# A fused two-layer transformer block: the weighing of a group's eight heads as one event instead of two

### What does this kernel compute?

```python
# L0_attn_b (POS), 16 heads of 8
scores = (einsum('bhid,bhjd->bhij', Q, K) + einsum('bhid,ijd->bhij', Q, rel_emb)) / sqrt(d)
attn = softmax(scores); out = einsum('bhij,bhjd->bhid', attn, V)
# L1_attn_a (FULL), 16 heads of 4, no mask, the left half of the features
energy = einsum('nqhd,nkhd->nqkh', q, k)
att = softmax(energy / scale, axis=2); out = einsum('nqkh,nkhd->nqhd', att, v)
...
x = x + L0_attn_a(ln(x)); x = x + L0_ffn(ln(x)); x = x + L0_attn_b(ln(x)); x = x + L0_ffn(ln(x))
x = x + L1_attn_a(ln(x)); x = x + L1_ffn(ln(x)); x = x + L1_attn_b(ln(x)); x = x + L1_ffn(ln(x))
```

### What does the change do?

The table of the places of weigh and renorm changes for POS and FULL. In POS the two weigh events of a group (one, at steps 3 and 4 behind the group's last unit) become one event for both sets of four heads at step 3, and renorm comes at step 4 instead of 5. In FULL the first set was weighed 3 steps behind the group's second unit and the second set 3 steps behind the last; now both are weighed in one event 3 steps behind the last unit. The count of multiplications is the same; per group there is one filling of a bank and one copy of 128x256 instead of two of 128x128. WINDOW had this form already and is as before.

```diff
 WEIGHING = (
-    (POS, 3, 3, "weigh", (0,)), (POS, 4, 3, "weigh", (1,)), (POS, 5, 3, "renorm"),
-    (FULL, 3, 1, "weigh", (0,)), (FULL, 3, 3, "weigh", (1,)), (FULL, 4, 3, "renorm"),
+    (POS, 3, 3, "weigh", (0, 1)), (POS, 4, 3, "renorm"),
+    (FULL, 3, 3, "weigh", (0, 1)), (FULL, 4, 3, "renorm"),
     (WINDOW, 3, 1, "weigh", (0, 1)), (WINDOW, 4, 1, "renorm"),
 )
```

### Where does the old version spend its time?

One profiled execution on the slowest core, in us unless ns is written; L12 is line 12 of the kernel. 1 busy time (PEld: TensorE's weight loads), 2 busy tenths in 40 slices (PEclk: granted clock), 3 DMA queues, 4 the chain that ended last, 5 costly groups with the idle time before them and its releaser, 6 DMA issues.

```text
span 405.9 us, 9802 instructions; the slowest of 8 cores (402.3 to 405.9 us)
## 1 busy us (share of the span) xinstructions
PE 319.8 (79%) x4102; PEld 265.0 (65%) x4102; DVE 237.8 (59%) x632; ACT 157.1 (39%) x380; POOL 37.4 (9%) x37
## 2 busy tenths in 40 slices
PE   0938788399999999897772999888786559997866
PEld 0626677389999988785561777676565356775655
DVE  4294455246544556464343888889256637986536
ACT  2513332014433334344120466656464202545660
POOL 7070000009620400000000000000000000000000
PEclk9977996779999999997896699999999588999998
DMA  7700027660503100001202000000000186000000
GB/s 165 274 1 2 1 62 163 166 157 2 107 2 87 21 2 2 2 2 27 54 0 63 18 3 2 2 2 4 2 0 2 38 155 119 2 3 2 0 2 27
DMA packets 19146, 17.66 MB, mean 44 GB/s; under 512 B 1184, under 2 KB 18080, under 8 KB 18464
## 3 DMA queue, kind: packets, MB, share of 16 engines
q1 hardware_dynamic: 19104, 17.05, 17.5%
HBM read 12.59 MB, written 4.46 MB: 42 GB/s over the span
## 4 chain that ended last, share of the span: by engine, by line
PE 58%; DVE 13%; ACT 13%; DMA 9%; issue 5%; SPq 1%; DVEq 0%; ACTq 0%
PE SB L830 9%; PE MB L932 8%; PE SB L852 7%; PE SB L801 6%; ACT PT L1070 4%; PE SB L813 4%; ACT sq L1141 3%; DMA QH<-q_scratch 3%; DVE MX L1230 2%; DMA PT<-packed_dram 2%; PE TB L842 2%; DMA QO<-slots_q 2%; PE SB L738 2%; PE SB L932 2%; PE TB L730 2%
## 5 line engine op out<-in xcount | busy, mean ns | idle before, releaser
L1070 ACT ACTIVATE PT<-SB 128x512 f32<-128x512 f32 x156 | 84.9, 595 | 109.5 <-PE SB L852 109.3
L1230 DVE TENSOR_REDUCE MX<-SB 128x128 bf16<-128x512 f32 (+3 forms) x122 | 100.1, 824 | 23.7 <-PE SB L801 12.4
L1238 DVE TENSOR_REDUCE NM<-TB 128x2 bf16<-128x256 bf16 (+2 forms) x83 | 38.7, 466 | 34.5 <-PE TB L842 34.2
L852 PE MATMUL SB<-negident_b,NM 128*128 128x256 bf16 (+1 forms) x372 | 50.7, 265 | 8.7 <-DVE NM L1238 8.7
L830 PE MATMUL SB<-QH,W 128*128 128x128 f32 x320 | 49.1, 292 | 0.0
L801 PE MATMUL SB<-QO,KO 128*128 128x128 bf16 x368 | 35.4, 232 | 17.3 <-DMA KO<-slots_k 7.7
L801 PEld LDWEIGHTS SB<-QO,KO 128*128 128x128 bf16 x368 | 23.8, 103 | 30.1 <-issue 17.3
L852 PEld LDWEIGHTS SB<-negident_b,NM 128*128 128x128 bf16 x372 | 31.5, 100 | 16.0 <-DVE NM L1238 11.2
L830 PEld LDWEIGHTS SB<-QH,W 128*128 128x128 f32 x320 | 41.6, 196 | 0.0
L730 PE MATMUL TB<-ident_b 128*128 128x128 bf16 x550 | 37.1, 229 | 4.6 <-ACT rs L1085 4.6
L730 PEld LDWEIGHTS TB<-ident_b 128*128 128x128 bf16 x550 | 35.0, 104 | 6.4 <-ACT rs L1085 5.4
(11 more groups left out here) (211 smaller groups left out, 390.5 us busy)
## 6 DMA issues: line engine op xcount, KB each, us to landing
QH<-q_scratch SPq DMA_DIRECT2D x4, 1024.0 KB, 8.5
W<-packed_dram SPq DMA_DIRECT2D x1, 1874.0 KB, 15.6
PT<-packed_dram SPq DMA_DIRECT2D x1, 968.5 KB, 8.4
W<-packed_dram SPq DMA_DIRECT2D x1, 932.0 KB, 11.0
slots_k<-K SPq DMA_DIRECT2D x4, 192.0 KB, 4.5
slots_q<-Q SPq DMA_DIRECT2D x4, 192.0 KB, 3.0
KP<-slots_k SPq DMA_DIRECT2D x4, 192.0 KB
QP<-slots_q SPq DMA_DIRECT2D x4, 192.0 KB
```

The lines of the kernel that those rows point to most:

```text
L852: ins = pe.matmul(dst, NM[:, r, i:i + 1].broadcast_to([P, P]), negident_b[:, :].unsqueeze(1).broadcast_to([P, reps, P]), start=False, stop ...
L1070: act.activation(probs(a, 2 * it + hg)[:, t, h0:h0 + nh, i0:i0 + ni], slots(a, r)[:, t, :, :], ACT.Exp, scale=8.0 ** -0.5).then_inc(draine ...
L1230: ins = dve.tensor_reduce(dst, src, AX.X, ALU.max)
L1238: dve.tensor_reduce(NM[:, r, 0:q], TB[:, 0:P * q].rearrange("p (q j) -> p q j", q=q), AX.X, ALU.max).then_inc(rowmax_ready, 1)
```

### How fast was the old version?

| what | value |
|---|---|
| median of 3 executions | 410.22 us (407.75 to 410.70) |
| the profiled execution, its own time | 407.97 us |
| its span, slowest core (all: 402.3 to 405.9) | 405.9 us |
| TensorE busy / weight loads busy | 319.8 us (79%) / 265.0 us (65%) |
| VectorE busy | 237.8 us (59%) |
| ScalarE busy | 157.1 us (39%) |
| chain that ended last: TensorE / VectorE / ScalarE / DMA | 58% / 13% / 13% / 9% |
| weigh (L932) on that chain | 8% of the span in MB, 2% in SB |

### What was expected?

The prediction took TensorE to be busy throughout in POS and to wait for the exponentials in FULL. On 410.2 us it added +4.9, -0.3 and -0.6, in sum +4.0: 414.2 us, range 411.0 to 416.5.

### Did it help?

New time over old: 1.0175, so slower.

The changed kernel took 416.02 us (414.72 to 417.47) beside 409.01 us before on the same chip, a ratio of 1.0175 with a 95% interval of 1.0143 to 1.0207: 7.0 us slower. In a second set of runs it took 415.69 us beside 409.12 us (1.0142, 1.0080 to 1.0204): 6.6 us slower. The ratios leave out executions in which the cores of one half of the chip took longer at a lower clock than those of the other, as one of the four did (416.41 us).

The account below looks back on a forecast made before the run.

Parts of the forecast that it names:

- The hidden time in FULL: FULL pipeline: merged, only one weigh per group hides 0.70 us; groups grow from 7.80 to 8.50 us, +4.9 us over seven groups.
- The size of the second weigh: FULL: the second weigh of a merged pair has nothing to hide in and costs its full 1.00 us.
- the 0.3 us expected back: Later groups of FULL: units shared with light work may gain more than 0.30 us by losing their weigh; -0.3 us.
- POS free of cost: POS: TensorE is busy for all of the stretch, so moving a weigh to the next unit costs nothing.
- 0.6 us given back by fewer copies: POS and FULL: half as many copies of weigh's results out of MB return 0.6 of 3.2 us waited.
- The last group of FULL taken as even: End of FULL: the early weigh leaves the time before the last shifts and reappears behind the last exponentials; no net change.
- The way to the faster side: POS and FULL: fewer fillings free nearly all 3.2 us, engines run ahead during FULL's long weigh; 407.0 us, no separate chance.

### Why was the prediction right in its cause and too small in its sum?

The kernel was forecast to become slower, 414.2 us in a range of 411.0 to 416.5 us; it took 416.0 us. As a change that is +7.0 us where +4.0 was forecast. The main cause is the forecast one: in the FULL attention a weigh of four heads had cost little because TensorE would have waited anyway, and two of them in one step hide only as much as one. That is 3.8 us in the mean of the cores. What the forecast did not see is that the half of the change in POS, which could have paid for this (6.3 us faster when only the weighs of POS are merged and renorm stays), pays nothing, because the renorm that moved with it takes the gain back.

**The time inside the range: in part luck.** The forecast started from 410.2 us, the median of three executions before; beside the change the same kernel took 409.0 us. Counted as a change the range was +0.8 to +6.3 us, and +7.0 lies above it. And of the +7.0 us only 3.8 come from the mechanism that was forecast, where its term alone was +4.9; the rest comes from steps that the sum had put at nothing or below.

**The hidden time in FULL: right, and shown.** The forecast was that a step of the pipeline without a weigh lasts 1.80 us because TensorE waits for the exponentials to empty a bank, and one with a weigh 2.10 us, so that the weigh's 1.00 us costs 0.30 us; merged, a group would take 8.50 us instead of 7.80. It takes 8.35 us (three steps of 1.79 to 1.80 us and one of 2.97), and the whole row of FULL's scores grew from 60.8 to 64.6 us in the mean of the cores. With the merge in FULL alone the same stage took 64.8 us and the kernel 412.5 us beside 409.0. That the place is the cause and not the form is shown by two kernels: with two events of the old form both put in the later step, the kernel took 417.3 us (scores of FULL 68.9 us), even more than merged; with the two in neighbouring steps it took 407.7 us (60.7 us), no slower than before. In the traces TensorE makes its multiplications in the order of the program: after the merged weigh the scores start at 252.52 us, when the weigh ends, although the exponentials that empty their banks ended at 251.52 us. The Trainium skill says the same of multiplications (TensorE: Matmul & The Clock Gate, Part 2, on loading the stationary operand), and the trace agrees.

**The size of the second weigh: forecast 1.00 us, measured 0.87 us.** 64 multiplications take 1.87 us in one burst and 32 take 1.00 us alone, so a group lost 0.56 us and not 0.70: 7 x 0.56 = 3.9 us instead of 4.9. The stage lost 3.8 us in the mean of the cores (3.9 on core 1), so of the 0.3 us expected back from groups that share their steps with light work at most 0.1 came. On FULL's pipeline the forecast, +4.6 us, was thus 0.7 to 0.8 us too high.

**POS free of cost, and 0.6 us given back by fewer copies: wrong, because renorm moved too.** The forecast looked at the weigh alone and left renorm's move, one step earlier, unpriced. The weigh's move does cost nothing (with it alone the kernel became faster, as below); but the earlier renorm stands just in front of light work that needs the same bank MB, and VectorE reads renorm's result out only after a reduction of 1.21 us that comes first in its order. The waits for the copy of weigh's result fell only from three of 0.4 us to one of 0.5 us (the forecast had taken them for 3.2 us, from a row that counts a wait both at the weight load and at the multiplication), and waits of 1.8 us and 1.2 us for VectorE's reading came in. The same 421 multiplications took 31.0 us after the change and 30.0 us before. And in the tail of POS the clock fell to half behind the wait of 1.2 us on several cores. Two kernels show it. With the weigh merged and renorm early in POS alone, the kernel took 408.7 us beside 409.0 us. With POS merged and only renorm put back to its old step it took 403.6 us beside 409.9 us, 6.3 us faster. There the clock stayed up through the tail until the last weigh was done on all 8 cores of the profiled execution (last weigh 1.98 us against 3.65). With renorm early it had fallen on 4 of 8 cores, with the whole change on 5 of 8. In the kernel before, where renorm is late too but the weighs are apart, it fell on 6 of 8; so the late renorm does not keep the clock up by itself, and which part of the merged tail does was not tested. So POS looked neutral only because a gain and a loss of about 6 us cancelled; 1.2 us of the gain is the one of other banks, below.

**The last group of FULL taken as even: right at full clock, wrong on some cores, and these count.** From the last scores to the last weigh it is 6.0 us before and after on cores whose TensorE kept its clock. Before and after, the last weigh stands behind a wait of 1.0 us for the last exponentials. But before, it is 32 multiplications, and 32 others ran 3 us ahead of it; after, all 64 stand behind the wait, and on some cores the clock is down to 1.2 GHz just for them. The repeat of the changed kernel shows both cases. Core 1 and then core 2, the last weigh in the timeline:

```profile
292.39 1.94 PE L932 MATMUL MB<-PT,VO 128*16 128x128 f32 x64 [1.00 <-issue]
```
```profile
290.76 3.50 PE L932 MATMUL MB<-PT,VO 128*16 128x128 f32 x64 [1.00 <-issue]
```

And the stretches of core 2 up to the fall of the clock and after it (length, TensorE busy, weight loads, VectorE, ScalarE, GpSimd, granted clock, ...):

```profile
286.00:289.40 3.40, 2.98 (x31) 1.97 (x28) 2.35 (x6) 2.69 (x6) 0.00 (x0) 1.00 0.00 0
289.40:290.60 1.20, 0.36 (x4) 0.08 (x1) 0.00 (x0) 1.16 (x3) 0.00 (x0) 1.00 0.00 0
290.60:294.02 3.42, 3.26 (x64) 2.88 (x64) 0.00 (x0) 0.06 (x1) 0.00 (x0) 0.50 0.00 0
```

TensorE is busy in only 0.36 of the 1.20 us of the second stretch; then the granted clock falls from 1.00 to 0.50, and the weigh takes 3.50 us instead of 1.94. The tail is then 7.5 us. The Trainium skill (TensorE: Matmul & The Clock Gate, Part 1) describes a gate with two states, 1.2 and 2.4 GHz, that is set by how busy TensorE has been recently; the granted clocks of 0.50 and 1.00 agree with it. In four profiles with FULL merged (the change and its repeat, the change with the banks of before, FULL merged alone) this is so on 8 of 32 cores, one in the change and four in its repeat. In five profiles without the merged weigh in FULL (the kernel before, POS merged alone, the two weighs in neighbouring steps, the kernel before with other banks, two separate weighs in one step) it is so on none of 40. The metric is the slowest core: in the changed kernel, its repeat and FULL merged alone the slowest core was one of these, with the banks of before it was not. So a term that is 0.2 us in the mean of the cores (0.8 us in the repeat) is up to 1.5 us in the result. How much of the median it makes is not settled: no kernel was run with this tail alone changed.

**An effect that no step had: the rotation of banks.** A merged event uses one turn less of the list of PSUM banks, so later work, in attentions that the change does not touch, gets other banks. The kernel before with only this turn made took 407.9 us beside 409.1 (ratio 0.9975, 0.9952 to 0.9998), 0.9 us of it in WINDOW, because a weigh no longer waits 1.25 us for the exponential that empties its bank. Each merge alone had this gain (WINDOW 40.0 and 39.7 us), both together did not: their rotation is as slow in WINDOW as that of before (41.0 and 40.8 us), and with the banks of before put back under the whole change it took 415.5 us beside 415.7 without. That is most of why the merge in FULL alone (+3.4 us) and the one in POS alone (-0.3 us) do not sum to the +6.6 us of the repeat. The whole change with the rotation of a single merge took 413.9 us, 1.8 us less than the repeat, with intervals that overlap. Without the gain of 1.2 us in each they would be +4.6 us (FULL, of which 3.9 us are its scores) and +0.9 us (POS), together +5.5 us; the 1.1 us that are left to +6.6 are not explained; they lie within the interval of the repeat (1.0080 to 1.0204, that is +3.3 to +8.3 us).

**The way to the faster side (407.0 us), in which VectorE and ScalarE run ahead during the long weigh: excluded.** After a step of 2.97 us the next ones take 1.79 us again, not less. That the ring of three pairs of banks leaves the other engines nothing to run ahead into is the likely reason; it was not tested. The other half of that way, 3.2 us freed by fewer fillings of MB in POS, had only three waits of 0.4 us to free.

### What carries over to other kernels?

In a pipeline whose main loop waits on another engine, as this one does in FULL, each step has a small amount of time in which side work is nearly free; here it was 0.70 us of a weigh of 1.00 us. Price a merge by how many such waits it leaves unused, and price every event that moves along with it: here a small read-out, one step earlier, held a shared bank and cost more than the burst that was merged. When an experiment changes the count of events, look whether a rotation of buffers moves with it, and hold it fixed, or two changes won't add up.

### What did the runs show of the hardware?

Four column strips of TensorE work at once: instructions of weigh last 272 ns each (128 rows by 16 columns, f32), yet 64 of them pass in 1.87 us, one every 29 ns. They start in fours, about 6 ns apart within a four, and the next four starts 0.11 us later. The Trainium skill describes such packing in TensorE: Matmul & The Clock Gate, Part 3, and the trace agrees that they overlap. Unexpected was that the second half of a burst of 64 adds only 0.87 us, eight fours of 0.11 us, where a burst of 32 by itself takes 1.00 us until the next scores.

Unexpected was also how easily TensorE's clock falls in the tails. In the tail of FULL it fell to half with no wait longer than 1.0 us before it, on 4 of 8 cores of one and the same execution; on core 2 TensorE had been busy 2.98 of 3.40 us and then 0.36 of 1.20 us. In the tail of POS, with the weigh merged, a renorm one step later kept the clock up on all 8 cores. The time from the last scores to the last weigh was then 7.6 us, instead of 9.2 us (clock up) to 12.0 us (clock down).
